# Output work of a transformer block cut into parts and spread over the next two tiles' attention

### What is the reference?

```python
x = x + 0.5 * ffn(layernorm(x))       # ffn(z) = z @ weight.T + pooled(z) @ disha
x = x + attn(layernorm(x))
x = x + 0.5 * ffn(layernorm(x))

# attn: q, k, v -> 16 heads of 64 -> latent 32, rotary turn on q and k, wqk on q
att = einsum('bhql,bhkl->bhqk', q_for_k, k_lat) * L ** (-0.5)
att = softmax(where(causal, att, -inf))
y = (einsum('bhqk,bhkl->bhql', att, v_lat) @ l2o_w.T + l2o_b)
out = y.reshape(B, T, C) @ cproj_w.T + cproj_b
```

### Which lines change?

`_behind` now takes a list of parts (tile, part) in place of a tile, and `_behind_of` hands out two parts in a batch's first step, four in the second and third, six in the fourth: a tile's parts 0 and 1 in the next step, its parts 2 and 3 in the one after (all four of the third tile in the fourth step). The last tile's output work has an order of its own (`_last`), with all projections ahead of the second feed-forward. The folding of the projection weights is followed by output work in the same step, so CP waits for its constant row. In a batch's first step the last multiplication of y comes a chunk earlier, and the first load of the turned x no longer waits for part of the feed-forward weight.

```diff
-def _behind(n):
-    o = [("CP", 0, 0), ("CP", 0, 1), ("st3", 0), ("CP", 1, 0), ("CP", 1, 1), ("ap3", 0), ("st3", 1),
-         ("CP", 2, 0), ("T3", 0), ("CP", 2, 1), ("ap3", 1), ("st3", 2), ("F2", 0, 0), ("T3", 1), ("F2", 0, 1),
-         ("CP", 3, 0), ("CP", 3, 1), ("ap3", 2), ("st3", 3), ("F2", 1, 0), ("T3", 2), ("F2", 1, 1), ("ap3", 3),
-         ("F2", 2, 0), ("T3", 3), ("F2", 2, 1), ("F2", 3, 0), ("F2", 3, 1)]
-    return [(k[0], n) + k[1:] for k in o]
+def _behind(subs):
+    o = []
+    for i, k in enumerate(subs):
+        o += [("CP",) + k + (0,)]
+        if i == 2:
+            o += [("T3",) + subs[0]]
+        o += [("CP",) + k + (1,)]
+        if i >= 1:
+            o += [("ap3",) + subs[i - 1]]
+        o += [("st3",) + k]
+        if i >= 2:
+            o += [("F2",) + subs[i - 2] + (0,), ("T3",) + subs[i - 1], ("F2",) + subs[i - 2] + (1,)]
+    if len(subs) == 2:
+        o += [("T3",) + subs[0]]
+    if len(subs) >= 2:
+        o += [("ap3",) + subs[-1], ("F2",) + subs[-2] + (0,), ("T3",) + subs[-1], ("F2",) + subs[-2] + (1,),
+              ("F2",) + subs[-1] + (0,), ("F2",) + subs[-1] + (1,)]
+    return o
+
+def _last(n):
+    o = []
+    for j in range(4):
+        o += [("CP", n, j, 0), ("CP", n, j, 1)] + ([("ap3", n, j - 1)] if j else []) + [("st3", n, j)]
+        o += [("T3", n, 0)] if j == 2 else []
+    o += [("F2", n, 0, 0), ("T3", n, 1), ("F2", n, 0, 1), ("ap3", n, 3)]
+    for j in range(1, 4):
+        o += [("F2", n, j, 0)] + ([("T3", n, j + 1)] if j < 3 else []) + [("F2", n, j, 1)]
+    return o

 def _behind_of(s, nt, ns):
-    if s == ns:
-        return [ns - 1]
     if nt < 3:
-        return [s - 1] if s >= 1 else []
+        return [(s - 1, j) for j in range(4)] if s >= 1 else []
     t = s % nt
-    late = [] if t == 0 else [s - 2, s - 1] if t == nt - 1 else [s - 2]
-    return [n for n in late if n >= 0]
+    if t == 0:
+        o = [(s - 1, 0), (s - 1, 1)]
+    else:
+        o = [(s - 2, 2), (s - 2, 3)] + [(s - 1, j) for j in range(4 if t == nt - 1 else 2)]
+    return [k for k in o if k[0] >= 0]

-    behind = [k for n in (_behind_of(s, nt, ns) if s >= 0 else []) for k in _behind(n)]
+    if s == ns:
+        behind = _last(ns - 1)
+    else:
+        behind = _behind(_behind_of(s, nt, ns)) if s >= 0 else []
     if s == (1 if nt >= 3 else 0):
-        behind = _project()
+        behind = _project() + behind

-        if c == (1 if nt >= 3 else 0) and s > 0:
+        if c == (1 if nt >= 3 and t > 0 else 0) and s > 0:
             o.append(("ymul", s - 1, 3))

-        K.wait_ge(pool, "pool", "me_in2", 0)
         load_xT(0)

             K.wait_ge(pe, "pe", "dve_done", ("y", n, 3))
+            K.wait_ge(pe, "pe", "dve_done", ("clo", 1))
```

### Where does the old version spend its time?

One profiled execution on the slowest core, in us unless ns is written; L12 is line 12 of the kernel. 1 busy time (PEld: TensorE's weight loads), 2 busy tenths in 40 slices (PEclk: granted clock), 3 DMA queues, 4 the chain that ended last, 5 costly groups with the idle time before them and its releaser, 6 DMA issues.

```text
span 2101.6 us, 37741 instructions; the slowest of 8 cores (2096.7 to 2101.6 us)
## 1 busy us (share of the span) xinstructions
PE 1756.9 (84%) x13339; PEld 632.5 (30%) x13578; DVE 1148.9 (55%) x2010; ACT 1361.6 (65%) x1417; POOL 349.8 (17%) x614
## 2 busy tenths in 40 slices
PE   3677888998987888999987789898998788988887
PEld 1332323333332333333332233333333233332222
DVE  6355556555656555646546655655555655543334
ACT  2234757877864566777774566787785456777882
POOL 3222121211112121111112211121021212011000
PEclk9899989999999999999999999999999999999999
DMA  9942303124032312314123132312314031111211
GB/s 237 215 112 44 101 6 101 46 73 130 31 116 56 97 60 81 81 66 131 51 76 101 56 81 86 101 56 81 111 46 131 18 92 63 51 41 41 81 41 71
DMA packets 65032, 171.32 MB, mean 82 GB/s; under 512 B 5969, under 2 KB 26705, under 8 KB 64850
## 3 DMA queue, kind: packets, MB, share of 16 engines
q1 hardware_dynamic: 43346, 143.72, 19.3%
q0 software_dynamic: 21504, 25.17, 8.4%
HBM read 126.92 MB, written 67.11 MB: 92 GB/s over the span
## 4 chain that ended last, share of the span: by engine, by line
PE 64%; DVE 12%; issue 11%; ACT 9%; DMA 3%; POOL 1%; DVEq 0%; SPq 0%; ACTq 0%; POOLq 0%
PE PS L610 10%; PE PS L662 10%; PE PS L679 9%; PE PS L588 8%; ACT PT L1045 8%; PE PS L703 7%; PE PS L653 6%; PE PS L642 5%; PE PS L708 4%; DVE bn L834 3%; DMA q_sb<-w_attn 2%; DVE w_sb L890 2%; PE PS L651 2%; PE PS L600 1%; DVE u_sb L890 1%
## 5 line engine op out<-in xcount | busy, mean ns | idle before, releaser
L1045 ACT ACTIVATE PT<-PS,bexp 128x1024 bf16<-128x1024 f32 (+4 forms) x1088 | 1158.2, 1114 | 540.8 <-PE PS L679 509.9
L679 PE MATMUL PS<-q_sb,k_sb 32*128 32x512 bf16 (+3 forms) x2560 | 297.8, 355 | 84.1 <-ACT PT L1045 79.6
L610 PE MATMUL PS<-lnT,wqk_w 128*128 128x512 bf16 x969 | 253.3, 390 | 70.0 <-DVE w_sb L890 43.1
L588 PE MATMUL PS<-me_w,xT_sb 128*128 128x512 bf16 x975 | 263.3, 402 | 31.6 <-DVE x_sb L861 16.2
L662 PE MATMUL PS<-me_w,lnT 128*128 128x512 bf16 x970 | 246.3, 385 | 14.7 <-issue 5.6
L703 PE MATMUL PS<-PT,v_sb 128*32 128x512 bf16 (+3 forms) x2560 | 237.6, 361 | 20.2 <-DVE PT L937 18.3
L834 DVE BATCH_NORM_STATS2 bn<-x_sb 128x6 f32<-128x512 f32 x384 | 244.7, 679 | 2.4
L708 PE MATMUL PS<-PT,consts_sb 128*32 128x512 bf16 (+3 forms) x2560 | 231.8, 352 | 0.0
L679 PEld LDWEIGHTS PS<-q_sb,k_sb 32*128 32x128 bf16 x2560 | 89.5, 91 | 375.1 <-issue 367.5
L890 DVE SCALAR_TENSOR_TENSOR u_sb<-PS,bqk,cos_sb 128x512 bf16<-128x512 f32 x128 | 95.9, 749 | 185.1 <-PE PS L610 183.7
L877 DVE SCALAR_TENSOR_TENSOR x_sb<-PS,x_sb 128x512 f32<-128x512 f32 x128 | 88.4, 691 | 189.9 <-PE PS L662 189.9
(11 more groups left out here) (105 smaller groups left out, 1497.5 us busy)
## 6 DMA issues: line engine op xcount, KB each, us to landing
x_sb<-x SPq DMA_DIRECT2D x64, 512.0 KB, 6.1
x_d<-x_sb SPq DMA_DIRECT2D x64, 512.0 KB, 2.9
x_sb<-x_d SPq DMA_DIRECT2D x64, 512.0 KB, 3.3
out<-x_sb SPq DMA_DIRECT2D x64, 512.0 KB, 2.6
xT_sb<-xT POOLq DMA_DIRECT2D x32, 512.0 KB, 12.6
x_sb<-ffnT SPq DMA_DIRECT2D x8, 512.0 KB, 11.4
cos_sb<-cos SPq DMA_DIRECT2D x16, 128.0 KB, 2.1
sin_sb<-sin SPq DMA_DIRECT2D x16, 128.0 KB, 2.6
```

The source lines that it names most:

```text
L588: mm = pe.matmul(bank(bk), xT3[:, d, 128 * j:128 * j + 128], me_w[:, 1024 * d + 512 * h:1024 * d + 512 * h + 512], start=(d == 0), stop=(d ...
L610: mm = pe.matmul(bank(bk), wqk_w[:, 1024 * d + 128 * m:1024 * d + 128 * m + 128], lnT2_3[:, d, :], start=(d == 0), stop=(d == 7))
L679: mm = pe.matmul(PS[:, 512 * r + off:512 * r + 512], k_sb[32 * r:32 * r + 32, 2048 * kt + T * g + 128 * (c % 4): 2048 * kt + T * g + 128 * ...
L1045: act.activation(PT4[:, e % 3, lo:hi, off:], PS3[:, lo:hi, off:], AF.Exp, bias=bexp[:, b:b + 1]).then_inc(*K.up("act_done", ("expA" if wha ...
```

### How long did it take before?

| | us |
|---|---|
| median of 3 runs | 2102.03 (2101.45 to 2105.7) |
| the profiled execution, its own time | 2103.19 |
| span of its slowest core (cores: 2096.7 to 2101.6) | 2101.6 |
| PE busy | 1756.9 (84%) |
| ACT busy | 1361.6 (65%) |
| DVE busy | 1148.9 (55%) |
| POOL busy | 349.8 (17%) |

### What was expected?

TensorE and ACT were taken to bound the fourth tile's stretch, dependency waits the receiving one. Fourth-tile stretches -55, receiving +52, last tile's attention -7 and tail -4 made about -14 us: 2088 us, range 2066 to 2104.

### Faster or slower?

Change in run time: +1.4%.

The changed kernel takes 2132.66 us (median; 2130.91 to 2135.15), the kernel before beside it 2101.74 us: a ratio of 1.0145, with a 95% interval of 1.0127 to 1.0163. It is slower by some 31 us.

The account below looks back on a forecast made before the run.

Parts of the forecast that it names:

- The saving: Fourth tile's stretch: without the two moved parts it takes 130 us, 18 to 20 less, three times (-55 in the sum).
- 21 us of TensorE: Two moved parts a batch: last feed-forward and projection matmuls priced from the means, a part some 10.5 us.
- my sum of -14: Whole kernel: -55 + 52 - 7 - 4, about -14 us, giving 2088 us.
- 88% of the time for both engines: Fourth tile's stretch: PE and ACT, level at 115 us, each busy 88%, as nearly in the last tile's stretch; 130 us.
- 7 us: Last tile's attention, taken as bound by ACT: gains about 7 us.
- The cost: Receiving stretches: each grows by 10 to 17 us, as new work fills dependency waits only in part; four times 13 us.
- The counter-case: Receiving stretches: moved VectorE work joins waiting chains, each grows the full 21 us, about 2110 us; slower overall given 0.12.
- 4 us for the tail: Tail, 12 us of idle PE in 42: projections first should give back 4 us.
- the zero for the start: Start: earlier turned x ends a 7.7 us wait, but loads of w_attn behind it are waited for anyway; counted nothing.

### Why was the prediction wrong?

**The main cause.** Each step runs the attention of one tile, and a batch has four. Below, the receiving steps are those that got two parts of output work (a batch's first step; in the first batch its second), the giving steps those that lost two (a batch's fourth step, and the last tile's). The moved work was cheap where it stood and dear where it went. With the old handing out put back, and all else as changed, the kernel took 2104.6 us in place of 2132.7. On one core of these two, the four receiving steps grow by 14.3, 12.9, 14.4 and 14.8 us (56 in all); the giving steps shrink by 10.1, 11.1, 8.6 and, for the last tile, 2.4 (32); the second steps grow by 8 in sum; the rest gives 4. That is the 28 us. In the mean of all eight cores the receiving steps grow by 52.5 us in all, the giving ones shrink by 28.5, and the second steps grow by 3.1.

**The saving was mis-sized, and this is the step that failed.** I priced the two parts that leave a batch's fourth step at 21 us of TensorE, and so took 18 to 20 us off each of three such steps. They lost 9.9 us in the mean. With the last tile's step I counted on 62 us from the giving steps and got 32; these 30 us are the greater part of the distance between my sum of -14 and the measured +28. In the third batch's fourth step TensorE's busy time fell by 8.4 us (158.7 to 150.4) and the step by 8.5, while TensorE's idle time stayed at 17.6: the step gave back what left TensorE, but that was 8.4 us and not 21. The price was wrong because I multiplied counts by mean durations (0.385 us for a matmul of the second feed-forward, 0.408 for one of the projection), and matmuls overlap: by busy time over count they are 246.3 / 970 = 0.254 and 145.3 / 482 = 0.301 us, which makes some 13 us of the two parts, before the constant row and the transposes. Of what is missing between 13 and 8.4 us, the lower clock of the step (0.97 against 0.98) is some 1.5 by estimate; the rest was not taken apart.

**Had the price been right, a floor would have held back the saving.** With 40 more matmuls left out of the fourth steps, some 10 us of TensorE, they took 165.0 us against 166.0; with VectorE's work left out of the same parts they took 165.6. With the old handing out, with the change and with those matmuls left out, ACT was busy 132 us each time, so 80% at the floor. I had counted on 88% of the time for both engines, read from the last tile's stretch, where 126.5 and 127.4 of 148 us are in truth 85 and 86%. TensorE's waits for exponentials rose from 8.0 to 10.4 and 14.6 us. The scores' banks go round between TensorE and ACT, and ACT waits in each round as well (43.5, 34.4 and 31.8 us, before exponentials that follow scores). What exactly makes up those rounds was not taken apart.

**The clock took part of the saving.** Where TensorE had less work, the granted clock was lower: with the old handing out, with the change, and with the matmuls left out besides, it was 0.98, 0.97 and 0.96 in the fourth step and 0.96, 0.93 and 0.85 in the last tile's. In the last tile's step I counted on 7 us; 2.4 came, and with still less work the step took 145.1 us in place of 143.4. The share not granted times the length of that step gives an estimate of what the clock cost there at most: 5.8, 10.0 and 21.8 us. The Trainium skill, in "TensorE: Matmul & The Clock Gate" (Part 1, the HAM clock gate), says that "the default state is throttled, and activity releases the throttle"; the traces agree (0.93 and then 0.85 as matmuls go), and here the activity that was taken away was useful work.

**The cost was right in size, for a wrong reason.** I gave the receiving steps 13 us each, as the part of 21 us of TensorE that their idle time would not take in. They paid 14 (13 in the mean of all cores). But 21 was too much, and idle time took in nothing: the two parts raised TensorE's busy time in the step by 14.6 us, and the step grew by as much, with its 21 us of idle time unchanged. Nor is TensorE's work alone what the step pays. With 10 us of the moved matmuls left out, a first step got only 4 us shorter, and TensorE waited 4.2 us more; with 6.3 us of VectorE's work left out, it got 1 us shorter. With all ten moved units nearly empty but in their places, it still took 85.8 us, against 76.4 without them and 90.4 with them full. In one batch's step of these, 8.8 us longer than without the units, the idle time is 4.2 us longer, up to 3.6 us go with the lower clock (0.94 against 0.98; an estimate), and about 1 us is the work left in the units. A single new wait of some 3.5 us is nearly as long as that added idle time. It comes of the banks: all dense units share two of them in the order of the program, a moved unit's bank was read by VectorE only after it had multiplied y, and the front unit that wanted this bank next waited for the read. So the empty units do not show a price for each place in the order; what they show is, in the main, one wait and a lower clock. A run with empty units and without that wait was not made, and what holds the step with full units, where the waits are many and short, stays open. In the first batch's receiving step 10 us of matmuls left out gave back 9.7 us on one core, but 5.7 in the mean of all eight.

**The order of the units is not the cure.** With the first projection put behind four front units, its wait of 2.6 us for y went, and the kernel took 2148.2 us; with five units moved ahead of the rotary units it took 2122.6, with both 2135.4. The first steps stayed at 87 to 95 us throughout, and the two edits together are no better than the change alone (2132.7).

**The counter-case had the outcome and not the mechanism.** I named as the strongest other way that VectorE's chains would make the receiving steps pay all of the 21 us, with a time of 2110. They paid 14, hardly any of it VectorE's own work, and the time went beyond 2110 because the saving was half of what I had taken (by my own terms that case should have read 2120).

**Start and tail.** I counted nothing for the earlier turned x and 4 us for the tail. The first tile's attention does end earlier (by 8.7 us on one core with the old handing out), and the tail is 1.4 us shorter there. In the mean of all cores the start gains 6.7 us and the tail 2.5, so both came, and the zero for the start was wrong by itself. But the first steps without moved work are 1.7 us longer than before, three times (2.6 in the mean of all cores; in the third batch the granted clock there is 0.98 against 1.00, and the cause was not looked for), and the whole, with the old handing out, is at 1.0008 (0.9988 to 1.0029) of the kernel before.

### What carries over to other kernels?

Price matmuls by busy time over count, not by their mean duration: they overlap, and here the mean made the moved work more than twice what the giving step gave back (21 us against 8.4). Do not count an engine's idle time as room: here 21 us of it took in nothing of the moved work. Before moving units, look at which banks and which in-order engines they share with the units that wait, and which new wait they bring: ten units with hardly any work still cost 9.4 us here, mostly through one wait and a lower clock. What a stretch saves when still more work leaves it can meet a floor set by its other loop; in this trace it showed as waits for the other engine that were already many and short.

### What did the runs show of the hardware?

A stretch with less work for TensorE was no faster, and slightly slower: with 40 matmuls fewer, the last tile's step took 145.1 us at a granted clock of 0.85, against 143.4 at 0.93 (145.3 and 144.0 in the mean of all cores, one execution each). In the changed kernel a dip of the clock follows a wait, where TensorE waited 2.6 us for y, up to 1106.4 us (windows of 2 us, core 0; columns as before):

```profile
1102.00:1104.00 2.00, 1.12 (x15) 0.30 (x14) 0.69 (x1) 1.89 (x3) 0.00 (x0) 1.00 0.01 2
1104.00:1106.00 2.00, 0.00 (x0) 0.00 (x0) 0.43 (x1) 1.40 (x2) 0.00 (x0) 0.95 0.00 0
1106.00:1108.00 2.00, 1.59 (x4) 0.53 (x5) 1.26 (x3) 0.00 (x0) 0.00 (x0) 0.50 0.00 0
1108.00:1110.00 2.00, 2.00 (x6) 0.72 (x5) 0.69 (x1) 0.00 (x0) 0.00 (x0) 0.50 0.00 0
1110.00:1112.00 2.00, 2.00 (x6) 0.64 (x5) 0.00 (x0) 0.00 (x0) 0.00 (x0) 0.50 0.00 0
1112.00:1114.00 2.00, 2.00 (x17) 0.58 (x16) 1.56 (x3) 0.76 (x1) 0.00 (x0) 0.85 0.03 10
```

The clock is at 0.50, the lower of its two levels (1.2 of 2.4 GHz), for some 6 us after the wait, while TensorE is at work, so the wait is followed by a loss of about 3 us of full speed.
